# First attention computed by query tiles, with whole score rows and transposed weights, in a kernel of two attentions and a mixture of experts

### What does this kernel compute?

```python
h = group_norm(x, 32 groups) * gn_w + gn_b                      # per image, 128 channels x 1024
q, k, v = split(qkv_w @ h + qkv_b)
attn = softmax((q^T k) * C ** -0.5, axis=-1)                    # first attention, 1024 x 1024
x = x + proj_w @ (v attn^T) + proj_b
t = tokens(x)                                                   # 1024 tokens x 128
y = layernorm(t)
yn = y / (norm(y) + 1e-12)
t = t + softmax((yn yn^T) ** 2) @ y                             # second attention
z = layernorm(t)
shared = (silu(z @ shared_gate) * (z @ shared_up)) @ shared_down
combine = top 2 of softmax(z @ router)                          # 8 experts, 64 hidden units each
routed = sum_e combine[:, e] * ((silu(z @ W_gate[e]) * (z @ W_up[e])) @ W_down[e])
out = from_tokens(t + shared + routed)
```

### Which lines change?

Scores are made once, by query tile: a tile of 128 queries against all 1024 keys in a whole slot of two banks (`scores`, six fp32r products). DVE takes the negated maximum of the row, ACT takes the exponential with that maximum as bias and with its row sum (`accum_out`), TensorE transposes the weights in 8 tiles of 128 (`turn_weights`), ACT copies them to SBUF, and `attend` multiplies them as stationary tiles with the values as the moving side, so that the sums come token-major. `context_tile` does the same in the second attention, after a product with zeros that opens each bank. `row_scores`, `max_diagonal`, `sum_e0`, `denominators` and the transposes of the two sums are gone. The down product of the experts is one plain fp32 product on `hidden` in place of three fp32r products of its split. The scale of the scores is folded into `qk`. PSUM is now three slots of two banks, used in the order of one list (`USES`), and two banks for sums. An image's first attention, with only the last two context tiles of the image before, now comes in one row, then the experts of the image before, then the whole Gram and six context tiles of the image. The cosine tokens are made in two halves. In the last image DVE and POOL share the weighing. The first image's second attention, before mixed into the next turn, follows its first. The diff, cut to its core; the new `steady` of GpSimd is `ln2_powers` and so on, that of TensorE begins with `attention(n)`; `LAST` is 3, `LATE` 6, `AHEAD` 3.

```diff
...
+def attention_uses(n):
+    uses = [(0, ("scores", 0), n), (1, ("scores", 1), n)]
+    for t in range(T):
+        uses.append((2, ("turned", t), n))
+        if t + 2 < T:
+            uses.append((t % 2, ("scores", t + 2), n))
+        if n > 0 and t == T - 3:
+            uses.append((2, "normed2", n - 1))
+    return uses + ([(2, "router", n - 1), (2, "skip", n - 1)] if n > 0 else [(2, "groups", 1)])
+def expert_uses(n, k):
+    return [((k * Q + q + 1) % 2, ("expert", k, q), n) for q in range(Q)]
...
-            def sum_e0(turn, k, tiles):
-                step = turn.count("A", K * (T - 1), k * (T - 1))
-                for t in tiles:
-                    slot, before = pair_of(turn, "score", k, t // 2)
-                    eng.wait_ge(pair_read[slot], before + 1)
-                    if t > 1:
-                        eng.wait_ge(e0_summed, step + t - 1)
-                    first = e0[:, 0, :] if t == 1 else e0_sum[:, cols(k)]
-                    eng.tensor_tensor(e0_sum[:, cols(k)], first, e0[:, t, :], ALU.add).then_inc(e0_summed, 1)
...
+            def steady(n):
+                bias_tokens(n)
+                ln2_powers(n - 1, 0, 1)
+                ln1_powers(n, 0)
+                for k in range(K):
+                    h_lo_half(n + 1, k)
+                ln1_powers(n, 1)
+                for k in range(K):
+                    for q in range(Q):
+                        weigh(n - 1, k, q)
+                if n + 2 < BATCH:
+                    group_rstd(n + 2)
...
+            def exp0(n, t):
+                slot, before = place(n, "scores", t)
+                eng.wait_ge(max_done, n * T + t + 1)
+                eng.activation(e0[:, t % 2, :], whole(slot), ACT.Exp, bias=negmax[:, t:t + 1],
+                               accum_out=den[:, t:t + 1]).then_inc(slot_read[slot], 1)
+            def read_turned(n, t):
+                slot, before = place(n, "turned", t)
+                eng.wait_ge(slot_filled[slot], before + 1)
+                copy(e0T[:, t % 2, :], whole(slot)).then_inc(slot_read[slot], 1)
...
+            def attention(n):
+                exp0(n, 0)
+                exp0(n, 1)
+                for t in range(T - 2):
+                    read_turned(n, t)
+                    exp0(n, t + 2)
+                if n > 0:
+                    normed2_hi(n - 1)
+                read_turned(n, T - 2)
+                read_turned(n, T - 1)
...
+            def scores(n, t):
+                if t == 0:
+                    query, queries_before = place(n, "query")
+                    eng.wait_ge(slot_read[query], queries_before + 1)
+                slot = fill(n, "scores", t)
+                three_wide(slot, u_hi[:, tile(t)], u_lo[:, tile(t)], h_hi, h_lo).then_inc(slot_filled[slot], 1)
+            def turn_weights(n, t):
+                scored, before = place(n, "scores", t)
+                eng.wait_ge(slot_read[scored], before + 1)
+                slot = fill(n, "turned", t)
+                for m in range(T):
+                    last = eng.transpose(slots[slot][:, m // TK, tile(m % TK)], e0[:, t % 2, tile(m)], ident[:, :])
+                last.then_inc(slot_filled[slot], 1)
+            def attend(n, t):
+                k, j = divmod(t, TK)
+                if t == 0:
+                    value, values_before = place(n, "value")
+                    eng.wait_ge(slot_read[value], values_before + 1)
+                if j == 0 and SUM_PLACE["attended", n] > 0:
+                    eng.wait_ge(total_read[k], SUM_PLACE["attended", n])
+                turned, before = place(n, "turned", t)
+                eng.wait_ge(slot_read[turned], before + 1)
+                for m in range(T):
+                    last = eng.matmul(total[k][:, tile(j)], e0T[:, t % 2, tile(m)], values[:, m, :],
+                                      start=(m == 0), stop=(m == T - 1))
+                if j == TK - 1:
+                    last.then_inc(total_filled[k], 1)
...
-            def row_scores(turn, t):
-                slot, before = pair_of(turn, "rowscore", t)
-                if t % TK == 0:
-                    eng.wait_ge(u_hi_done, turn.count("A", K, t // TK + 1))
-                if before > 0:
-                    eng.wait_ge(pair_read[slot], before)
-                for k in range(K):
-                    last = eng.matmul(pair[slot][:, k, :], u_hi[:, tile(t)], h_hi[:, cols(k)], start=True, stop=True)
-                last.then_inc(pair_filled[slot], 1)
...
+            def context_tile(n, t):
                 if t == 0:
                     for k in range(K):
-                        if total_reads_before(turn, "context") > 0:
-                            eng.wait_ge(total_read[k], total_reads_before(turn, "context"))
-                eng.wait_ge(e1_done, turn.count("B", T, t + 1))
-                for k in range(K):
-                    last = eng.matmul(total[k][:, :], x1[:, t, :], e1[:, t % RING, cols(k)],
-                                      start=(t == 0), stop=(t == T - 1))
-                    if t == T - 1:
+                        eng.wait_ge(total_read[k], SUM_PLACE["context", n])
+                if t % TK == 0:
+                    eng.wait_ge(normed1_done, K * n + t // TK + 1)
+                eng.wait_ge(e1_done, n * T + t + 1)
+                for i in range(T):
+                    k, j = divmod(i, TK)
+                    if t == 0 and j == 0:
+                        eng.matmul(total[k][:, :], zeros[:, 0:P], zeros[:, :], start=True, stop=False)
+                    last = eng.matmul(total[k][:, tile(j)], e1[:, t % RING, tile(i)], x1[:, t, :],
+                                      start=False, stop=(t == T - 1 and j == TK - 1))
+                    if t == T - 1 and j == TK - 1:
                         last.then_inc(total_filled[k], 1)
                 if t < T - 1:
                     last.then_inc(context_step, 1)
...
-            def scores(turn, k, p):
-                slot, before = pair_of(turn, "score", k, p)
-                if before > 0:
-                    eng.wait_ge(pair_read[slot], before)
-                if p == 0:
-                    eng.wait_ge(diag_done, turn.count("A", T, (k + 1) * TK))
-                for j in range(2):
-                    t = 2 * p + j
-                    dst = pair[slot][:, j, :]
-                    eng.matmul(dst, ones_r[:, :], maxdiag[:, k * TK:(k + 1) * TK, :].rearrange("p t c -> p (t c)"),
-                               start=True, stop=False)
-                    eng.matmul(dst, h_hi[:, tile(t)], u_hi[:, cols(k)], start=False, stop=False)
-                    eng.matmul(dst, h_hi[:, tile(t)], u_lo[:, cols(k)], start=False, stop=False)
-                    last = eng.matmul(dst, h_lo[:, tile(t)], u_hi[:, cols(k)], start=False, stop=True)
...
-            def down(turn, k, parts=range(Q)):
-                for q in parts:
-                    eng.wait_ge(hidden_split, turn.count("D", K * Q, k * Q + q + 1))
-                    hi, lo = hidden_parts(turn.images["D"], k, q)
-                    for w, h in ((down_hi, hi), (down_hi, lo), (down_lo, hi)):
-                        last = eng.matmul(total[k][:, :], w[:, tile(q)], h, start=False,
-                                          stop=(q == Q - 1 and w is down_lo))
...
-            def denominators(turn, k):
-                eng.wait_ge(e0_summed, turn.count("A", K * (T - 1), (k + 1) * (T - 1)))
-                eng.wait_ge(turned_read[k], turned_before(turn, k, "denominator"))
-                for j in range(TK):
-                    last = eng.matmul(turned[k][:, j:j + 1], e0_sum[:, tile(k * TK + j)], ones[:, 0:1],
-                                      start=True, stop=True)
-                last.then_inc(turned_filled[k], 1)
...
+            def down(n, k):
+                for q in range(Q):
+                    if n < LAST:
+                        eng.wait_ge(hidden_done[k], Q * n + q + 1)
+                    elif q % 2 == 0:
+                        eng.wait_ge(hidden_done[k], Q * n + q // 2 + 1)
+                    else:
+                        eng.wait_ge(last_weighed[k], q // 2 + 1)
+                    last = eng.matmul(down_sum(n, k), routed_down[:, q, :], hidden[:, q, cols(k)],
...
+            def attention(n):
+                for t in range(2):
+                    scores(n, t)
+                    if n > 0:
+                        context_tile(n - 1, LATE + t)
+                for t in range(T):
+                    turn_weights(n, t)
+                    if t + 2 < T:
+                        scores(n, t + 2)
+                    if t > 0 and t < T - 1:
+                        attend(n, t - 1)
+                    if n > 0 and t == T - 3:
+                        turn_normed2(n - 1)
+                if n == 0:
+                    group_means(1)
+                    attend(n, T - 2)
+                else:
+                    route(n - 1)
+                    attend(n, T - 2)
+                    turn_skip(n - 1)
+                attend(n, T - 1)
```

(160 more changed lines are left out.)

1457 lines of the change are left out of this document (532 added, 925 removed).

### Where does the old version spend its time?

How to read it: one execution, slowest core, us unless ns; L and a number is a source line. 1 busy time by engine, 2 the same in 40 slices (tenths; PEclk the granted TensorE clock), 3 DMA queues, 4 the chain that set the end, 5 groups by cost and what they waited for, 6 DMA issues and landing times.

```text
span 442.5 us, 4470 instructions; the slowest of 8 cores (435.0 to 442.5 us)
## 1 busy us (share of the span) xinstructions
PE 393.0 (89%) x1493; PEld 265.9 (60%) x1493; DVE 261.0 (59%) x642; ACT 197.2 (45%) x284; POOL 151.9 (34%) x131
## 2 busy tenths in 40 slices
PE   2778994999999959999999969999999949998966
PEld 2555663666676746666666746666676736647644
DVE  3737368454834797454744798644734793356566
ACT  2322252754336436663336427663333327943251
POOL 2225553000864262110865172200862240040072
PEclk9979997999999996999999996999999978997997
DMA  5400002000000270400000270200000250000371
GB/s 136 117 0 1 1 6 90 1 1 0 2 0 0 28 166 1 143 0 0 1 0 0 34 161 1 95 0 0 1 0 1 71 124 0 1 1 24 64 156 47
DMA packets 12264, 16.33 MB, mean 37 GB/s; under 512 B 4112, under 2 KB 5584, under 8 KB 12240
## 3 DMA queue, kind: packets, MB, share of 16 engines
q1 hardware_dynamic: 11264, 15.71, 14.3%
q10 hardware_dynamic: 976, 0.33, 0.3%
HBM read 13.80 MB, written 2.23 MB: 36 GB/s over the span
## 4 chain that ended last, share of the span: by engine, by line
PE 73%; DVE 17%; issue 4%; ACT 3%; DMA 1%; POOL 0%; SPq 0%; DVEq 0%; POOLq 0%; ACTq 0%
PE total L928 12%; PE total L960 11%; PE total L1023 6%; PE pair L897 4%; PE turned L884 4%; PE pair L898 4%; PE pair L945 4%; DVE cosT L1447 4%; PE pair L900 4%; PE pair L947 3%; PE pair L948 3%; PE pair L949 3%; PE pair L912 3%; PE total L1015 2%; PE pair L858 2%
## 5 line engine op out<-in xcount | busy, mean ns | idle before, releaser
L477 POOL TENSOR_TENSOR e_sum<-e_sum,e 128x512 f32<-128x512 f32 x48 | 62.0, 1291 | 27.4 <-ACT e L631 23.1
L1313 DVE TENSOR_REDUCE rowmax<-pair 128x1 f32<-128x1024 f32 x32 | 39.0, 1222 | 46.6 <-PE pair L912 46.6
L631 ACT ACTIVATE e<-pair 128x1024 f32<-128x1024 f32 x32 | 32.8, 1024 | 63.1 <-PE pair L949 63.1
L960 PE MATMUL total<-e,values 128*128 128x512 f32 x128 | 60.8, 596 | 0.0
L928 PE MATMUL total<-e,x 128*128 128x512 f32 x128 | 59.9, 593 | 0.0
L619 ACT ACTIVATE e<-pair 128x1024 f32<-128x1024 f32 x32 | 32.6, 1018 | 40.6 <-PE pair L900 40.6
L483 POOL TENSOR_TENSOR hidden<-hidden,combine_rows 128x512 f32<-128x512 f32 x28 | 37.3, 1358 | 34.5 <-DMA combine_rows<-combine_scratch 28.3
L945 PE MATMUL pair<-maxdiag,ones_r 128*128 128x512 f32 x64 | 34.8, 543 | 3.0 <-DVE maxdiag L1320 2.3
L928 PEld LDWEIGHTS total<-e,x 128*128 128x128 f32 x128 | 24.1, 189 | 19.2 <-issue 16.7
L897 PE MATMUL pair<-cos_hi 128*128 128x512 f32 x64 | 31.5, 492 | 3.7 <-DVE cos_lo L1343 3.0
L622 ACT ACTIVATE e<-e 128x1024 f32<-128x1024 f32 x32 | 33.9, 1059 | 1.0
(11 more groups left out here) (220 smaller groups left out, 786.2 us busy)
## 6 DMA issues: line engine op xcount, KB each, us to landing
combine_rows<-combine_scratch SPq DMA_DIRECT2D x32, 256.0 KB, 7.1
image<-in_x SPq DMA_DIRECT2D x8, 256.0 KB, 4.6
imageT<-in_x_tokens SPq DMA_DIRECT2D x4, 512.0 KB, 4.2
out<-skip SPq DMA_DIRECT2D x8, 256.0 KB, 2.3
hidden<-in_L_ffn_W_gate SPq DMA_DIRECT2D x1, 256.0 KB, 6.4
hidden<-in_L_ffn_W_up SPq DMA_DIRECT2D x1, 256.0 KB, 6.7
hidden<-in_L_ffn_W_down SPq DMA_DIRECT2D x4, 64.0 KB, 2.5
hidden<-in_L_conv_qkv_w ACTq DMA_DIRECT2D x1, 192.0 KB, 4.2
```

Source lines behind the costliest of these rows:

```text
L477: eng.tensor_tensor(e0_sum[:, cols(k)], first, e0[:, t, :], ALU.add).then_inc(e0_summed, 1)
L960: mm = eng.matmul(total[k][:, :], values[:, t, :], e0[:, t, :], start=(t == 0), stop=(t == T - 1))
L1313: eng.tensor_reduce(rowmax[:, t:t + 1], pair[slot][:, :, :].rearrange("p k n -> p (k n)"), AX.X, ALU.max)\
```

### How fast was the old version?

| | before |
|---|---|
| time, median of 3 | 443.76 us (442.8 to 445.39) |
| profiled execution: its own time, span of the slowest core | 444.2 us, 442.5 us |
| PE busy, of the span | 393.0 us, 89%, 1493 instructions |
| PEld | 265.9 us, 60% |
| DVE | 261.0 us, 59% |
| ACT | 197.2 us, 45% |
| POOL | 151.9 us, 34% |
| chain that ended last | PE 73%, DVE 17%, issue 4%, ACT 3%, DMA 1% |
| granted TensorE clock, mean of this core | 0.934 |

### What was predicted before the run?

The prediction took TensorE to bound the kernel, busy for 89% of the span. Savings of 10 us work, 12 us turns' waits, 8 us first turn and 4 us tail sum to 34; keeping 30 gave 414 us, range 399 to 432.

### Did it help?

New time over old: 0.975, so faster.

The changed kernel took 433.56 us (median of 4 runs, 430.91 to 452.61) against 443.56 us for the kernel before on the same chip: a ratio of 0.975 (95% interval 0.970 to 0.980). The change made the kernel 10 us faster, where 30 were forecast; 433.56 lies above the range, 399 to 432.

The account below looks back on a forecast made before the run.

Parts of the forecast that it names:

- The first turn: First image's turn: maxima no longer need their own scores and half the norm lies under the attention; 8 us less.
- the new waits: In the attention: waits of two score slots and a single transpose slot fit under 4 us of TensorE per query tile.
- TensorE's work: Matmuls and transposes removed against those added, per image: net 2.5 us less, 10 us in all.
- The turns' waits: Two steady turns and the last: 3 us less waiting and 1 us less low clock in each, 12 us.
- The tail: End of the kernel: it loses the splits of hidden, 4 us less.
- The strongest way to lose: In the sums: 128-column fp32 matmuls at 0.30 us each in long runs; 512 add 45 us, ending near 455.

Follow-up runs that it names:

- e0T: Not a run: a tile that ACT works on in the changed kernel's profile, 1.03 us from 52.39 us; TensorE also waits for it in the second steady turn.

### Why was the prediction wrong?

The direction was right, but 30 us were forecast and 10 came. Two steps failed and one term was mis-sized. The first turn was to be 8 us shorter and came out 1.9 us longer, since the norm of the next image moved behind the attention. The waits taken back in the three turns behind it came back in other places, since the new waits did not all fit under a query tile. And the saving of TensorE's work was forecast at 10 us and is about 4. The terms of the sum are told one by one.

**The main cause of the measured gain** is that VectorE no longer makes the cosine tokens (the scaled tokens that the Gram products of the second attention start from) while GpSimd weighs the experts' hidden units. TensorE waited 18.6 us for them before, 14 us of it during the weighing, and not at all after, and time lost to low clock fell from 29 to 16 us. With the cosine tokens put back late in the changed kernel, it took 463.4 us against 438.7 (on another chip), with 14 us more idle time and 10 us more lost to clock on the profiled cores; that is slower than the kernel before (447.4 beside it). So without the early tokens the rest of the change, the rewritten attention and the new order together, costs 3%, and with them it is 2% faster. The early tokens alone, put into the kernel before, brought 3 us, since the second half still met the weighing there and VectorE had no room for it: they work through the new arrangement, not by themselves. What the new arrangement as a whole owes to the rewrite and what to the new order, no run tells apart.

**TensorE's work: forecast 10 us less, measured about 4.** This term was mis-sized. The 56 products that fell away per image take 0.232 us each, not 0.24, which gives 13.0 us instead of 13.4. Sixteen tiles of sums at 1.78 us against 1.72 cost 1.0 us per image more, where the forecast put nothing. The plain fp32 down product takes 7.06 us, not 6.9. With 3.3 us for the transposes and denominators that fell away and 14.5 us for all that was added, the net is 0.9 us per image and not 2.5. That the removed and the added work are both on the path is shown: with 128 score products put back the kernel took 35 us more, with the 256 transposes made twice 33 us more. The rewrite traded one for the other.

**The turns' waits: forecast 12 us, the three turns became 9.1 us shorter, work included.** The forecast was 3 us less waiting and 1 us less low clock in each. TensorE's idle time in the three turns went from 18.8 to 21.4 us, so no waiting was taken back in sum: 14 us of waits for the cosine tokens went and more than that came. It was low clock that fell, from a mean granted clock of 0.95 in each turn to 0.95, 0.97 and 1.00, about 7 us in all, where the forecast had 3. That 9.1 lies near 12 is thus in part luck. The step that failed is that a query tile's new waits fit under 4 us of TensorE. Inside the attention they did: 4.04 us per tile without a gap. At its end they did not. The second norm goes through the one PSUM slot that the transposed weights need; the next transposes waited 2.5 us for x_lo, the low part of the transposed norm, in each of the three turns, the router 1.2 us for the last copy, and in two of the three turns the clock was at its lower level for about 4 us behind each of them. With the norm moved to slot 0 the kernel took 431.0 us, 8 us less, and 7.4 us of waiting were gone. The forecast went through the tile's loop and not through the list of all uses of slot 2. Further, the first expert products wait for shared_hidden, the shared expert's hidden units (5.1 us in all four images) and the first Gram products for cos_lo, the low part of the transposed cosine tokens (7.0 instead of 3.0 us).

**The first turn: forecast 8 us less, measured 1.9 us more.** This is the largest miss, 10 us. The attention itself did shorten: from the first query product to the end of its last sum it took 41 us instead of 49. Then comes a serial chain behind the last tile (start us, us, engine, tile, line):

```profile
52.39 1.03 ACT e0T L467
...
54.57 0.56 POOL gn_rstd L394
55.13 1.63 POOL ln_pow L399
...
57.59 1.11 DVE cosT L1186 x4
...
61.42 0.71 ACT h_full L515
...
62.20 1.28 POOL h_lo L387
...
63.62 0.76 PE slot L648
```

The next image's group means are taken only after the last transposes, so its queries start at 63.62 us, after 6.1 us of idle time. From 52.4 to 74.8 us TensorE is busy 11.5 us at a mean granted clock of 0.77, where the kernel before was busy 16.1 us at 0.94 from 52.4 to 75.0 us. Half of the norm lay under the attention as forecast, but the next image's norm, which had lain there before, now stood behind it. In addition the first query product started later, at 15.1 us instead of 12.7 on average over the eight cores (16.05 and 12.21 on the profiled ones), with the projection bias landing later. With the first tokens loaded behind the weights again, the wait for the bias went, the product started about 1 us earlier, and the kernel took no measurably different time (440.0 us, ratio 0.984 against 0.981). So the early load explains about 1 us of the later start, and the rest is open.

**The tail: forecast 4 us, measured 3.1.** It was to lose VectorE's splits of the experts' hidden units into high and low parts. TensorE's waits for them there, 3.9 us before, are 1.1 us for the weighed hidden after, so step and size hold; no run tests the tail by itself.

**The strongest way to lose, 128-column fp32 matmuls that slow down to 0.30 us in long runs,** did not come: eight take 1.78 us, 0.22 each, in the sums of both attentions wherever the clock is full.

### What carries over to other kernels?

When a rewrite swaps kinds of work on the engine that bounds the kernel, price both sides per tile from starts, and expect little if both are on the path. List every use of a buffer that is newly shared, in the order in which the engines come to it: one foreign use between two tiles of a loop cost 8 us of 439 here. Two instructions that contend (VectorE's scalings and GpSimd's products) are worth ordering apart, but only where their engine has room for it earlier: the same reordering gave 3 us in one arrangement and 25 us in the other. And after a change, compare idle time stretch by stretch: a wait that is gone from the list may stand there under other names.

### What did the runs show of the hardware?

- VectorE's 128x128 `tensor_scalar` took 0.34 us alone (all 32 cosine tiles of the changed kernel, 339 to 347 ns) and up to 1.32 us in the kernel before, while GpSimd multiplied two SBUF tiles at 1.24 us per product (six in 7.41 us). The Trainium skill, "SBUF — State Buffer", section "Who interferes with whom", says that `tensor_scalar` can enter a two-port mode when its operands allow it, and that it then shares a port pair with GpSimd, which the one that issues first holds for its whole instruction while the other is blocked; this case's trace agrees, with held-up tiles about as long as one product.
- The clock also fell without any idle time ahead of it. In the changed kernel with the first tokens loaded later, while TensorE was busy without a gap from 80 to 97 us:

```profile
89.00:95.00 6.00, 6.00 (x36) 5.47 (x35) 0.00 (x0) 3.26 (x6) 0.00 (x0) 0.81 0.00 0
```

  The granted clock is 0.81 in each of these microseconds, neither 1.2 nor 2.4 GHz, and not a mixture of the two. It is 0.81 over the same 6 us on all four cores of this die and 1.00 on the four of the other, and it is back at 1.00 from 95.5 us on, with TensorE as busy as before. The profile of the changed kernel on the first chip has no such stretch on any core. Its time there was 433.6 us, with a mean clock of 0.963 to 0.972 on the eight cores, against 438.7 us and 0.944 to 0.963 on the last chip, where such stretches occur; how much of the 5 us they make was not separated. The Trainium skill, "TensorE: Matmul & The Clock Gate", section "Seeing it yourself", names a third state of 13/16 (81.2%, 1.95 GHz), set for a whole die by a peak-current limiter once three of its cores run dense matmuls and held while the load lasts. The trace agrees with the level and with the whole die; it does not agree that the state lasts as long as the load, and no run here shows what sets it.
- A row of exponentials with bias and sum took ScalarE 1.12 us per 128x1024 tile in the changed kernel, and 0.19 us more to read the sum out, against 1.02 us without both. Over 32 tiles that is about 9 us of ScalarE, in place of the 72 us for which the sum of exponentials had kept GpSimd busy.
